# Layer 1 attention in units of two token tiles begun inside the expert loop, and layer 0's large probability tiles transposed by DMA

**Profiler page.** How to read it: one execution, slowest core, us unless ns; L and a number is a source line. 1 busy time by engine, 2 the same in 40 slices (tenths; PEclk the granted TensorE clock), 3 DMA queues, 4 the chain that set the end, 5 groups by cost and what they waited for, 6 DMA issues and landing times.

```text
span 797.5 us, 13078 instructions
## 1 busy us (share of the span) xinstructions
PE 635.6 (80%) x4712; PEld 420.4 (53%) x4712; DVE 526.8 (66%) x1261; ACT 373.6 (47%) x851; POOL 279.9 (35%) x242
## 2 busy tenths in 40 slices
PE   3857985778888989999999989869545634669997
PEld 1313433546555656666556558759423423447775
DVE  6776676676868687796887863547825343656665
ACT  2443445565656575665775752425331111264442
POOL 3044764333434444453544521435421110133000
PEclk9999997989999999999999999979866665679999
DMA  9300100000201000000000024000044442000000
GB/s 326 143 1 0 53 5 7 2 1 1 107 1 47 1 1 1 1 1 1 1 1 1 2 83 128 1 1 2 20 66 63 75 74 25 1 0 1 15 14 27
DMA packets 65759, 25.92 MB, mean 33 GB/s; under 512 B 54256, under 2 KB 61728, under 8 KB 65440
## 3 DMA queue, kind: packets, MB, share of 16 engines
q1 hardware_dynamic: 48288, 24.04, 10.8%
q10 hardware_dynamic: 17408, 1.05, 1.4%
HBM read 20.89 MB, written 4.19 MB: 31 GB/s over the span
## 4 chain that ended last, share of the span: by engine, by line
PE 47%; DVE 25%; ACT 9%; SPq 8%; issue 5%; DMA 3%; POOL 3%; ACTq 0%; DVEq 0%
PE psS L1317 21%; PE psO L1317 10%; PE psM L1317 7%; PE psT L1429 5%; SPq L423 4%; SPq L421 4%; DVE negmax L999 3%; DVE pt_region L1009 3%; POOL q_region L458 2%; DVE wkv_region L992 2%; ACT wq_region L644 2%; DMA q_region<-packed_heads 1%; PE psT L1317 1%; DMA packed_heads<-wq_region 1%; PE psT L1683 1%
## 5 line engine op out<-in xcount | busy, mean ns | idle before, releaser
L472 POOL TENSOR_TENSOR wq_region<-wq_region,rinv 128x128 f32<-128x128 f32 (+7 forms) x128 | 146.7, 1146 | 167.5 <-DVE rinv L987 167.5
L1317 PE MATMUL psS<-k_region,q_region 128*128 128x512 bf16 (+5 forms) x896 | 169.3, 324 | 18.1 <-POOL q_region L458 5.3
L1317 PE MATMUL psO<-pt_region,v_region 128*128 128x512 bf16 x432 | 115.1, 384 | 25.4 <-DVE wkv_region L992 25.4
L1317 PEld LDWEIGHTS psS<-k_region,q_region 128*128 128x128 bf16 x896 | 86.0, 101 | 81.1 <-issue 19.0
L633 ACT ACTIVATE pt_region<-psT 128x512 bf16<-128x512 f32 (+3 forms) x192 | 87.2, 490 | 83.2 <-PE psT L1429 82.2
L999 DVE TENSOR_REDUCE negmax<-psS 128x1 f32<-128x128 f32 (+7 forms) x128 | 95.7, 748 | 34.2 <-PE psS L1317 33.5
L644 ACT ACTIVATE wq_region<-psS,negmax 128x128 f32<-128x128 f32 (+7 forms) x128 | 95.0, 742 | 46.8 <-DVE negmax L999 46.0
L1009 DVE TENSOR_TENSOR pt_region<-psT,pt_region 128x512 bf16<-128x512 f32 (+3 forms) x192 | 100.5, 551 | 17.5 <-ACT pt_region L633 16.6
L1429 PE MATMUL psT<-ident,wq_region 128*128 128x128 f32 x576 | 87.5, 279 | 3.9 <-DVE pt_region L1009 3.8
L1317 PEld LDWEIGHTS psO<-pt_region,v_region 128*128 128x128 bf16 x432 | 41.4, 99 | 55.6 <-issue 29.7
L1429 PEld LDWEIGHTS psT<-ident,wq_region 128*128 128x128 f32 x576 | 62.9, 143 | 13.4 <-issue 5.7
(11 more groups left out here) (216 smaller groups left out, 1020.2 us busy)
## 6 DMA issues: line engine op xcount, KB each, us to landing
packed_heads<-wq_region SPq DMA_DIRECT2D x8, 384.0 KB, 2.9
q_region<-in_wq SPq DMA_DIRECT2D x1, 2048.0 KB, 12.8
pt_region<-in_wo SPq DMA_DIRECT2D x4, 512.0 KB, 10.4
q_region<-packed_heads SPq DMA_DIRECT2D x128, 16.0 KB, 2.1
k_region<-in_w SPq DMA_DIRECT2D x2, 792.0 KB, 5.8
pt_region<-in_wmod SPq DMA_DIRECT2D x1, 1536.0 KB, 16.0
x<-in_x SPq DMA_DIRECT2D x2, 512.0 KB, 5.5
q_region<-in_wkv SPq DMA_DIRECT2D x1, 1024.0 KB, 8.1
```

The lines of the kernel that those rows point to most:

```text
L472: g.tensor_tensor(probs[:, u % 4, 0:w], probs[:, u % 4, 0:w], rinv[:, u % 4:u % 4 + 1].to_broadcast([P, w]), ALU.mult).then_inc(normed, 1)
L1317: return te.matmul(out_, lhsT=lhsT, rhs=rhs, start=start, stop=stop)
```

**Timings so far.**

| what | before |
|---|---|
| time, median of 3 | 800.98 us |
| profiled execution | 799.3 us, span 797.5 us |
| PE busy over the span | 635.6 us (80%) |
| DVE busy over the span | 526.8 us (66%) |
| ACT busy over the span | 373.6 us (47%) |
| POOL busy over the span | 279.9 us (35%) |
| 490 to 585 us, expert loop: PE / DVE busy, granted PE clock | 74.17 / 57.10 us, 0.87 |
| 585 to 690 us, layer 1 attention: PE / DVE busy, granted PE clock | 52.83 / 49.25 us, 0.61 |
| 690 to 797 us, layer 1 projection and experts: PE / DVE busy, granted PE clock | 92.34 / 65.08 us, 0.94 |

**Reference program.**

```python
x = L0_attn_x                                  # (1, 1024, 256)
h = _layernorm(x) * (1 + ca) + sa              # 6 modulation rows from a condition vector, both layers
x = x + ga * _L0_attn_ref(h, ...)              # 16 query heads, 4 key/value heads, head size 128, causal
h = _layernorm(x) * (1 + cb) + sb
x = x + gb * _L0_ffn_ref(h, ...)               # top 4 of 128 mixtures of 8 basis experts, one shared expert
h = _layernorm(x) * (1 + ca) + sa              # layer 1, its own rows
x = x + ga * _L1_attn_ref(h, ...)
h = _layernorm(x) * (1 + cb) + sb
x = x + gb * _L1_ffn_ref(h, ...)               # 8 experts of 176, top 2, one shared expert

def _L0_attn_ref(...):                         # t = 1024
    scores = einsum('bgqtd,bgksd->bgqts', q, k) / sqrt(128)
    probs = softmax(where(causal, scores, -inf))
    out = einsum('bgqts,bgksd->btgqd', probs, v).reshape(b, t, 2048)
    return out @ wo

def _L1_attn_ref(...):                         # attention between the 16 heads of ONE token, head size 16
    q, k, v = x @ Wq.T + bq, x @ Wk.T + bk, x @ Wv.T + bv      # each (B, S, 16, 16)
    q, k = rope(q), rope(k)
    att = softmax(einsum('bshd,bstd->bsht', q, k) / 4)
    out = einsum('bsht,bstd->bshd', att, v)
    return swapaxes(out, 1, 2).reshape(B, S, 256) @ Wo.T + bo
```

**Change tried.** For tiles 4 to 7 the kernel no longer transposes on TensorE. ScalarE scales the exponentials by the reciprocal row sum and writes the high bf16 half, VectorE scales again and subtracts to write the low half, and one transposing DMA per unit on the SyncE queue carries both halves of all blocks from SBUF to SBUF into `pT`, whose layout is changed to fit. GpSimd's normalisation is left to tiles 0 to 3. The group's product with the values comes two steps later in this half, and the step count rises by two. Layer 1 attention works in units of two tiles (256 rows in DRAM, 512 columns of scores), so there are four units where there were eight; projections and rotary terms of tiles 0 to 5 are placed inside the expert loop, where unit 0's scores and softmax stand too. Values are read by the SyncE queue, the keys of units 2 and 3 by the ScalarE queue. The block-diagonal buffers are cleared by four DMAs of 2 MB each from a DRAM row of zeros, no longer by GpSimd.

```diff
+    PG = 2 * P // TG
     LAG = 3
+    TURN = NT // 2
+    UT = TURN * HQ
+    GT = TURN * NG
+    NTURN = 4
...
-        pT = pt_region[:, :].bitcast(BF16).rearrange("p (b w j h n) -> p b w j h n", b=2, w=2, j=NT, h=QPG)
+        pT = pt_region[:, :].bitcast(BF16).rearrange("p (b j w h n) -> p b j w h n", b=2, w=2, j=NT, h=QPG)
...
-        wgu_f = slot(1, 3).rearrange("p (m k n) -> p m k n", m=2, k=KE)
+        p_hl = slot(1, 3).bitcast(BF16).rearrange("p (s j w n) -> p s j w n", s=NTURN, j=NT, w=2)
+        wgu_f = slot(6, 7).rearrange("p (k n) -> p k n", k=KE)
...
+        ZQ = [slot(1, 3), pt_region[:, 4096:8192]]
+        ZV = [slot(4, 6), pt_region[:, 0:4096]]
+        q_bd, v_bd = ([a.bitcast(BF16).rearrange("p (j n) -> p j n", j=PG) for a in z] for z in (ZQ, ZV))
+        k_in = slot(3, 4)[:, 0:1024].bitcast(BF16).rearrange("p (b j n w) -> p b j n w", b=2, j=PG, w=2)
...
-            return [(st_ - NU - 6) // 3] if st_ >= NU + 6 and (st_ - NU - 6) % 3 == 0 else []
-
-        NSTEP = NU + 20
+            return [(st_ - NU - 6) // 3] if NU + 6 <= st_ < NU + 20 and (st_ - NU - 6) % 3 == 0 else []
+
+        NSTEP = NU + 22
...
-        WSPLIT = [(NT - 1) * HQ + 1 + 2 * n_ for n_ in range(6)]
+        WSPLIT = [(NT - 1) * HQ + n_ for n_ in (3, 4, 9, 10, 12, 14)]
...
+        EARLY = {5: [0], 6: [1], 7: [2], 8: [3, 4], 9: [5]}
...
+        def keys_in(queue, p):
+
+            if p >= 2:
+                queue.wait_ge(s1_ps, p - 1)
+            queue.wait_ge(packed_out[p % 2], 16 * (p // 2 + 1))
+            for a in range(TG):
+                queue.dma_start(k_in[a * D1:(a + 1) * D1, p % 2, :, :, :].rearrange("p j n w -> p j (n w)"),
+                                scratch[p, a * PG:(a + 1) * PG, 1].rearrange("j d n -> d j n")).then_inc(k_loaded[p % 2], 16)
 
...
+            for u in range(UT, NU):
+                i, h = unit(u)
+                G = u // QPG
+                sp.wait_ge(p_hi, u - UT + 1)
+                sp.wait_ge(p_lo, u - UT + 1)
+                sp.wait_ge(pv, G - 1)
+                sp.dma_start_transpose(
+                    pT[:, G % 2, 0:i + 1, :, h % QPG, :].rearrange("p j w n -> p (j w) n"),
+                    p_hl[:, u % NTURN, 0:i + 1, :, :].rearrange("p j w n -> p (j w n)")).then_inc(turned[u % NTURN], 16)
+                if u == 7 * HQ - 2:
+                    sp.wait_ge(scores, 7 * HQ)
+                    sp.dma_start(wgu_f, d["wg"].rearrange("(k p) n -> p k n", p=P)).then_inc(loaded["wgu"], 16)
+                if u == WSPLIT[1] - 1:
+                    sp.wait_ge(w_lo, 2)
+                    sp.dma_start(wgu_f, d["wu"].rearrange("(k p) n -> p k n", p=P)).then_inc(loaded["wgu"], 16)
 
...
+            def queries_in(p):
+
+                if p < 2:
+                    sp.wait_ge(zeroed[p], 16)
+                else:
+                    sp.wait_ge(s1_ps, p - 1)
+                sp.wait_ge(packed_out[p % 2], 16 * (p // 2 + 1))
                 for a in range(TG):
-                    tok = scratch[t, a * D1:(a + 1) * D1]
-                    rows = qk_bd[a * D1:(a + 1) * D1, b, :, :]
-                    sp.dma_start(rows[:, :, 2 * H1 * a:2 * H1 * (a + 1)], tok[:, 0].rearrange("j d n -> d j n")) \
-                        .then_inc(qk_in[b], 16)
-                    sp.dma_start(rows[:, :, TG * 2 * H1:QKROW], tok[:, 1].rearrange("j d n -> d j n")) \
-                        .then_inc(qk_in[b], 16)
+                    sp.dma_start(q_bd[p % 2][a * D1:(a + 1) * D1, :, 2 * H1 * a:2 * H1 * (a + 1)],
+                                 scratch[p, a * PG:(a + 1) * PG, 0].rearrange("j d n -> d j n")).then_inc(q_in[p % 2], 16)
+
+            def values_in(p):
+
...
+            sp.wait_ge(w_lo, 4)
+            clear(0, ZQ[0])
+            clear(1, ZQ[1])
+            write_heads(0)
+            queries_in(0)
+            keys_in(sp, 0)
+            sp.wait_ge(pair_used, 5 * NT)
+            clear(2, ZV[0])
+            write_heads(1)
+            queries_in(1)
+            keys_in(sp, 1)
+            sp.wait_ge(basis_sum, NT)
+            clear(3, ZV[1])
+            values_in(0)
+            write_heads(2)
+            queries_in(2)
+            values_in(1)
+            values_in(2)
+            write_heads(3)
+            queries_in(3)
+            values_in(3)
...
-                pool.wait_ge(rinv_ready, u + 1)
-                g.tensor_tensor(probs[:, u % 4, 0:w], probs[:, u % 4, 0:w],
-                                rinv[:, u % 4:u % 4 + 1].to_broadcast([P, w]), ALU.mult).then_inc(normed, 1)
+                if u < UT:
+                    pool.wait_ge(rinv_ready, u + 1)
+                    g.tensor_tensor(probs[:, u % 4, 0:w], probs[:, u % 4, 0:w],
+                                    rinv[:, u % 4:u % 4 + 1].to_broadcast([P, w]), ALU.mult).then_inc(normed, 1)
...
-                    g.memset(slot(1, 4)[:, 0:4608], 0.0).then_inc(zeroed, 1)
...
-                if LAG <= st_ < NU + LAG:
+                                 pv_bank(G).rearrange("p (h n) -> p h n", h=QPG), ACT.Copy).then_inc(oT_hi, 1)
+                if LAG <= st_ < UT + LAG:
...
+                if UT + 1 <= st_ <= NU:
+                    u = st_ - 1
+                    i, h = unit(u)
+                    act.wait_ge(rinv_ready, u + 1)
+                    if u >= UT + NTURN:
+                        act.wait_ge(turned[u % NTURN], 16 * ((u - UT) // NTURN))
+                    s.activation(p_hl[:, u % NTURN, 0:i + 1, 0, :],
+                                 probs[:, u % 4, 0:(i + 1) * P].rearrange("p (j n) -> p j n", n=P), ACT.Copy,
+                                 scale=rinv[:, u % 4:u % 4 + 1]).then_inc(p_hi, 1)
...
+            turned_high(0)
+            exp1(1)
+            heads_out(0)
+            keys_in(act, 2)
+            packed_high(NT - 2)
+            packed_high(NT - 1)
+            turned_high(1)
+            exp1(2)
+            heads_out(1)
+            turned_high(2)
+            keys_in(act, 3)
+            heads_out(2)
+            exp1(3)
+            turned_high(3)
+            heads_out(3)
...
+                if UT + 2 <= st_ <= NU + 1:
+                    u = st_ - 2
+                    i, h = unit(u)
+                    dve.wait_ge(p_hi, u - UT + 1)
+                    if u >= UT + NTURN:
+                        dve.wait_ge(turned[u % NTURN], 16 * ((u - UT) // NTURN))
+                    v.scalar_tensor_tensor(out=p_hl[:, u % NTURN, 0:i + 1, 1, :],
+                                           in0=probs[:, u % 4, 0:(i + 1) * P].rearrange("p (j n) -> p j n", n=P),
+                                           scalar=rinv[:, u % 4:u % 4 + 1], in1=p_hl[:, u % NTURN, 0:i + 1, 0, :],
+                                           op0=ALU.mult, op1=ALU.subtract).then_inc(p_lo, 1)
...
+                        if j == 3 and t in (5, 6, 7):
+                            queries_and_keys(t - 5)
...
+            def head_scores(p):
+
+                b = p % 2
+                pe.wait_ge(q_in[b], 128 * (p // 2 + 1))
+                pe.wait_ge(k_loaded[b], 128 * (p // 2 + 1))
+                pe.wait_ge(pair_used, 5 * NT)
+                if p >= 2:
+                    pe.wait_ge(sub_ready, p - 1)
+                for j in range(PG):
+                    q2 = q_bd[b][:, j, :].rearrange("p (n w) -> p n w", w=2)
+                    ins = three(psPS[b][:, j * H1:(j + 1) * H1], q2[:, :, 0], q2[:, :, 1],
+                                k_in[:, b, j, :, 0], k_in[:, b, j, :, 1], True, True)
+                ins.then_inc(s1_ps, 1)
+
...
-            def head_attention(t):
-                if t + 2 < NT:
-                    qkv(t + 2)
-                if t < NT:
-                    head_scores(t)
-                if t >= 1:
-                    weigh_values(t - 1)
-                if t < NT:
-                    turn(t)
...
+                for u in EARLY.get(t, []):
+                    if u >= 3:
+                        queries_and_keys(u)
+                    values(u)
+                if t == NT + 1:
+                    head_scores(0)
+            turn(0)
+            head_scores(1)
+            weigh_values(0)
+            for u in (NT - 2, NT - 1):
+                queries_and_keys(u)
+                values(u)
+            turn(1)
+            head_scores(2)
+            weigh_values(1)
+            turn(2)
+            weigh_values(2)
+            head_scores(3)
+            turn(3)
+            weigh_values(3)
 
```

More of the change, by code:

```diff
@@ L242, in build_program @@
         wo_done = sem("wo_done")
-        res_read = sem("res_read")
+        p_hi = sem("p_hi")
+        p_lo = sem("p_lo")
+        turned = [sem(f"turned{s}") for s in range(NTURN)]
         w_hi = sem("w_hi")
@@ L268, in build_program @@
         heads_ready = sem("heads_ready")
-        zeroed = sem("zeroed")
+        zeroed = [sem(f"zeroed{n}") for n in range(4)]
         packed_out = [sem(f"packed_out{b}") for b in range(2)]
-        qk_in = [sem(f"qk_in{b}") for b in range(2)]
+        q_in = [sem(f"q_in{b}") for b in range(2)]
```

(133 more changed lines are left out.)

354 lines of the change are left out of this document (133 added, 221 removed).

**Forecast.** TensorE was taken to pace layer 0's large tiles and the SyncE queue layer 1 attention; 801 - 28 (layer 0) - 35 (layer 1 net) = 738 us, between 705 and 785 us.

**Effect.** Change in run time: -3.9%.

The kernel takes 769.42 us after the change (median of four runs, 768.57 to 769.94) and 801.05 us before it: a ratio of 0.9608, with a 95% interval of 0.9591 to 0.9625, so 31.6 us or 3.9% faster. 738 us were forecast, with 705 as the lower and 785 as the upper bound.

The account below looks back on a forecast made before the run.

Parts of the forecast that it names:

- TensorE sets the pace of the large tiles before the change: Layer 0 attention, large tiles: TensorE paces, 73.80 and 77.21 of 80 us busy; VectorE next, 62.70 and 64.44 us.
- Moving the transposes frees 57 us of TensorE: Layer 0, tiles 4 to 7: 416 transposes at 275 ns go, freeing some 57 of about 225 us.
- Relieved of them, these units would take 190 to 200 us in place of 225, 28 us less: Layer 0, tiles 4 to 7: VectorE, staying at about 180 us, comes nearest the pace; a gain of 28 us.
- The transposing DMA might take 3 us, at worst 5 us a unit, and become the pace: Layer 0, tiles 4 to 7: 3 us allowed; at 5 us, 64 DMAs need 320 us, whole 861 us; slower 0.11.
- Layer 1 attention is paced by the SyncE queue: Layer 1 attention before the change: issues 0.49 us apart, sixteen reads 7.8 us of the 10.47 us per tile.
- Three units left behind the loop, for which some 50 us would do: Layer 1 attention behind the expert loop: halved issues per tile and three units left save 50 of 105 us.
- Six tiles' projections would make the expert loop 15 us longer: Expert loop: layer 1 projections and rotary work, about 3 us TensorE and 4 us VectorE each, add about 15 us.
- The net of this half: Layer 1 half: 50 us saved behind the expert loop, about 15 us added inside it, net gain 35 us.

**Why the prediction was right about the direction and wrong about the size.**

The change brought 31.6 us where 63 were forecast. The main cause of the measured gain is the layer 1 half, attention in units of two tiles with part of its projections moved ahead: with that half alone the kernel took 778.04 us against 799.45 us for the kernel before, timed on the same chip. What its parts are worth singly (fewer reads, keys on another queue, earlier projections), no run separates. Two things kept the rest from coming. Tiles 4 to 7 of layer 0 attention, once TensorE was relieved, ran into a serial ring between VectorE and ScalarE: moving the row maximum to the head of VectorE's order, with the work unchanged, brought 757.10 us and took 11.7 us out of these tiles. And all four units of layer 1 attention, not three, were left behind the expert loop.

- **TensorE sets the pace of the large tiles before the change: right in the main.** It was 95% busy between 250 and 388 us with its transposes and 85% busy without them. But with TensorE transposes in all tiles and the row maximum moved to the head of VectorE's order, these tiles took 236.9 us in place of 218.1, so the order of VectorE's work had a part in the pace too.
- **Moving the transposes frees 57 us of TensorE: too high.** The forecast wrote 416 times 275 ns, which is 114 us; 57 us is the share of the group's busy time. Neither is what TensorE sheds, as transposes overlap with other products: its busy time in tiles 4 to 7 fell from 205.8 to 170.4 us, 35 us.
- **Relieved of them, these units would take 190 to 200 us in place of 225, 28 us less: the first step that failed.** They took 207.6 us, 10.5 us less than the 218.1 us in the kernel that differs in this half alone. The start of 225 us was itself some 9 us too high: from the first to the last row maximum the kernel before took 215.8. For the new pace I had compared busy sums, and taken the largest, VectorE's 180 us. The sum was not too low, VectorE was busy for 167.2 us. But it cannot run ahead: it takes a unit's row maximum only after the reciprocal of the unit before, which waits for that unit's exponential on ScalarE, which waits for its row maximum. In tile 6 that chain is 2.32 us a unit at its shortest and 4.26 us for a unit at which a group of four heads ends: 3 x 2.32 + 4.26 = 11.2 us a group and 44.9 us a tile, of the 50.9 us that tile 6 took. With 25.2 us less VectorE work between 250 and 388 us these two steps did not change, and the whole kernel gained 5 to 6 us. With the ring loosened the tiles still took 195.9 us, so it is not the only limit; what holds them there is open.
- **Tile 7 was not seen at all.** It became 5.1 us longer than before. Half of the expert weights' staging space went to the probabilities, so the weights are now loaded in two rounds within this tile. In the kernel with the layer 1 half alone, which loads them so too, tile 7 took 66.2 us against 63.8 before; the transposes by DMA add the other 2.7, and VectorE waits 12.4 us for the weights' high halves there, against 4.8 with that half alone and 6.7 before.
- **The transposing DMA might take 3 us, at worst 5 us a unit, and become the pace: it did not.** It lands 4.2 us after its issue in the median, while the next units go on. When they carried four blocks instead of ten to sixteen, the time was 769.89 us, the same. Four of tile 7, 512 KB each, were issued back to back at 421.99, 423.98, 426.47 and 428.70 us, 2.24 us apart, which makes 234 GB/s. The Trainium skill, "DMA: Bandwidth & Descriptors", section "Latency and other measured facts", gives 261 GB/s for a transposing DMA with a non-contiguous middle dimension and 350 to 400 for a contiguous one; this trace, where the destination is non-contiguous, lies a little below the first.
- **Layer 1 attention is paced by the SyncE queue: right for the larger part.** Of the 86.0 us behind the loop the queue, with the landings of its writes and reads, holds the chain of work for 56 us, from 578.3 to 634.0: it issues reads at 0.5 to 0.7 us each, 1.2 us right behind a clear, and TensorE waits 3.7 to 6.7 us at a time for them.
- **Three units left behind the loop, for which some 50 us would do: the second step that failed.** The stretch took 86.0 us where it had taken 115.1, a gain of 29 us for the 50 forecast. The first unit's heads were written to DRAM only 1.8 us before the last basis product ended, and its scores started 22.8 us after it, so all four units are left. Up to 578.3 us, 17 us, the chain goes through projections and rotary terms of tiles 2 and 3, which had been counted as done inside the loop. The queue's own 56 us are more than the whole forecast. I had counted queries and keys per tile as halved. They are, but the eight value reads of each unit moved from ScalarE's queue to SyncE's, which makes 25 issues where two tiles had 34 (17 where ScalarE's queue reads the keys). The 2 MB clear in front of the first unit's value reads adds to it: they took 9.30 us to issue, and 4.16 us with the clears as memsets.
- **Six tiles' projections would make the expert loop 15 us longer: too high, for the same reason.** From the last row maximum to the last basis product the kernel before took 98.2 us, the changed one 104.4, and the one with the layer 1 half alone 103.0: 5 to 6 us more. VectorE's last step of the rotary terms starts at 544.99 and 555.99 us for tiles 0 and 1, and at 566.99, 574.54, 579.20 and 586.30 us for tiles 2 to 5: four of the six finish behind the loop, which ends at 561.4. In the kernel with the layer 1 half alone the last basis product came 9.2 us later than before, of which 4.5 us already stood at the last row maximum, and the stretch behind fell by 30.3 us. The net of this half was therefore 21 us and not 35: both of its terms were too large, and their errors cancelled in part, which is luck.

**What to carry to other kernels.**

When the busiest engine is relieved, the next limit is not the next largest busy sum but possibly a loop of dependences across engines. Walk one unit through the timeline, instruction by instruction, and add up the chain that returns to the same instruction; an engine's program order (here the reciprocal ahead of the next row maximum) is a link of it as much as data are. The same order may be good under one limit and bad under another: the row maximum first brought 12 us here and cost some 25 us where TensorE did the transposes. And when transfers are made fewer, count the issues that each queue holds afterwards, with those that moved there, and check in the trace that work placed inside an earlier loop is finished before its end. Busy time of one group of instructions is not what its engine sheds when the group goes, where it overlaps with others.

**What the runs showed of the hardware that was not expected.**

A queue's issues slow down behind a large transfer on it. Eight DMAs of 32 KB were issued over 9.30 us right after a clear of 2 MB that landed 7.6 us after its issue, and over 4.16 us without that clear. Why the issue itself slows, no run here shows. And transposing DMAs of 320 to 512 KB, with the DMA engines busy 70 to 82% of the time between 280 and 440 us, went on beside the compute, and their length had no measurable cost: with four blocks each, landing in 2.5 us in place of 4.2, the kernel took 769.89 us and not 769.42. Only with the row maximum first did ScalarE wait for them, 3.5 us between 250 and 388 us.
